# Layer 0 of a graph-and-attention network: key and value tiles from block 40 on, query tiles every 4.25 blocks

## The diff under test

The key and value chain starts at block 40 instead of 100, with a tile every 6.6 blocks instead of every 4 (tile 24: block 198 instead of 196). The query chain starts at block 212 instead of 222, with a tile every 4.25 blocks instead of every 4 (tile 24: block 314 instead of 318). No stage is added or dropped, and the distances between the stages of a tile stay.

```diff
@@ def plan()
     for t in range(T):
-        s = 100 + 4 * t
+        s = 40 + 33 * t // 5
         put("kv_project", t, s)
         put("kv_low", t, s + 2)
         put("kv_key", t, s + 4)
         put("kv_sum", t, s + 6)
-        s = 222 + 4 * t
+        s = 212 + 17 * t // 4
         put("query", t, s)
         put("query_low", t, s + 2)
         put("query_key", t, s + 4)
```

## The program it belongs to

```python
# graph step: N = 3125 rows, 256 columns, E = 100000 edges
vals = support[edge_col] * edge_w[:, None]
output = jax.ops.segment_sum(vals, edge_row, num_segments=N)
# mixer: linear attention with 8 heads of 32
q, k, v = jnp.split(jnp.einsum('nfc,oc->nfo', x, Wqkv), 3, axis=-1)
q = elu(q) + 1.0
k = elu(k) + 1.0
kv = jnp.einsum('nshd,nshm->nhmd', k, v)
ksum = jnp.sum(k, axis=1)
z = 1.0 / (jnp.einsum('nlhd,nhd->nlh', q, ksum) + EPS_ATTN)
t = jnp.einsum('nlhd,nhmd,nlh->nlhm', q, kv, z)
x1 = layer_norm(t + x, ln1_g, ln1_b)
```

## Baseline

| | before |
|---|---|
| time, median of 3 | 2011.76 us (2010.64 to 2012.35) |
| the profiled execution's own time | 2012.43 us |
| its span | 2010.6 us |
| mean granted TensorE clock | 0.872 of full speed |
| TensorE matmul busy | 1605.5 us (80%) |
| VectorE busy | 1109.7 us (55%) |
| GpSimd busy | 825.2 us (41%) |
| ScalarE busy | 783.8 us (39%) |
| GpSimd's 488 gathers | 473.0 us, 969 ns each |

### Profiler output for the unedited kernel

The page is one execution under the profiler, slowest core; times in us unless marked ns, Lnnn a source line. Parts: engine busy times, 40 slices in busy tenths (PEclk is TensorE's granted clock), DMA queues, the critical chain, the costliest instruction groups (busy, mean ns, idle before and its releaser), DMA issues. The chain is left out here.

```text
span 2010.6 us, 31038 instructions
## 1 busy us (share of the span) xinstructions
PE 1605.5 (80%) x8723; PEld 1324.6 (66%) x8724; DVE 1109.7 (55%) x2613; ACT 783.8 (39%) x2489; POOL 825.2 (41%) x996
## 2 busy tenths in 40 slices
PE   4879699958889887648999999944776919986993
PEld 3757377647768755547999999932443519985883
DVE  6887866688885554773322232338992173443222
ACT  4259287727776666302332222211221204440110
POOL 1577656656666775003333333311544600002551
PEclk9879699969999997558999999977995559996997
DMA  4134422433356335161111111133422301222444
GB/s 144 55 97 102 81 81 87 81 75 87 96 175 176 105 104 78 35 220 32 34 34 34 35 36 35 34 120 112 131 69 48 84 8 73 94 115 82 141 153 156
DMA packets 96383, 177.79 MB, mean 88 GB/s; under 512 B 20211, under 2 KB 64737, under 8 KB 96036
## 3 DMA queue, kind: packets, MB, share of 16 engines
q0 software_dynamic: 37440, 104.85, 20.2%
q1 hardware_dynamic: 57614, 70.62, 10.5%
q10 hardware_dynamic: 1238, 1.23, 0.2%
HBM read 140.57 MB, written 37.91 MB: 89 GB/s over the span
## 5 line engine op out<-in xcount | busy, mean ns | idle before, releaser
L508 POOL DMA_INDIRECT g_rows<-support,g_idx x488 | 473.0, 969 | 238.9 <-issue 124.5
L980 PE MATMUL bank<-g_rows,g_hot 128*128 128x256 f32 x976 | 300.6, 426 | 87.6 <-DVE g_acc L736 49.5
L980 PEld LDWEIGHTS bank<-g_rows,g_hot 128*128 128x128 f32 x976 | 183.4, 208 | 158.1 <-issue 108.0
L736 DVE TENSOR_TENSOR g_acc<-g_acc,bank 128x256 f32 x488 | 204.3, 419 | 139.0 <-PE bank L980 87.9
L1295 ACT ACTIVATE ex_hs<-bank,ex_b 128x128 f32<-128x128 f32 x456 | 124.1, 383 | 323.6 <-PE bank L1219 323.6
L1219 PEld LDWEIGHTS bank<-ex_xt,ex_w 128*128 128x128 f32 x1824 | 214.0, 193 | 4.7 <-DVE ex_xt L1308 0.9
L1219 PE MATMUL bank<-ex_xt,ex_w 128*128 128x128 f32 x1824 | 214.5, 276 | 1.2 <-DVE ex_xt L1308 1.2
L1359 PE MATMUL bank<-ffn_w,ex_hs 128*128 x912 | 206.1, 379 | 0.0
L550 ACT ACTIVATE g_hot<-g_hot,g_recw 128x128 f32<-128x128 f32 x488 | 159.1, 393 | 86.0 <-DVE g_hot L730 85.9
L1359 PEld LDWEIGHTS bank<-ffn_w,ex_hs 128*128 128x128 f32 x912 | 168.9, 190 | 20.6
L936 PE MATMUL bank<-ffn_w 128*128 128x272 f32 (+1 forms) x640 | 160.6, 395 | 18.8 <-ACT ffn_w L560 18.6
(11 more groups left out here) (341 smaller groups left out, 2680.1 us busy)
## 6 DMA issues: line engine op xcount, KB each, us to landing
ffn_w<-in_f_w SPq DMA_DIRECT2D x16, 1024.0 KB, 11.8
hidden<-rt_ht SPq DMA_DIRECT2D x25, 512.0 KB, 2.6
f_wd<-in_f_wd SPq DMA_DIRECT2D x8, 1024.0 KB, 5.8
g_rows<-support,g_idx POOLq DMA_INDIRECT x488, 2.8
cmb0y<-results SPq DMA_DIRECT2D x10, 640.0 KB, 9.6
graph<-pr_gr SPq DMA_DIRECT2D x25, 132.0 KB, 1.7
support<-g_td SPq DMA_DIRECT2D x25, 128.0 KB, 1.7
normed<-rt_xs SPq DMA_DIRECT2D x25, 128.0 KB, 1.7
```

The source lines that it names most:

```text
L508: pool.indirect_dma_start(out=rows[j % RING][:, :], out_offset=None, in_=d.support, in_offset=bass.IndirectOffsetOnAxis(ap=idx[:, j:j + 1] ...
L736: dve.tensor_tensor(a, a, out_bank[j % 6].unsqueeze(1), ALU.add).then_inc(s_add, 1)
L980: pe.matmul(out_bank[j % 6], hot[j // EB % 3][:, j % EB, :], rows[j % RING][:, :], start=True, stop=True).then_inc(s_sum, 1)
```

## A guess before measuring

Two engines were taken to bound the loop in turns, TensorE once key and value tiles joined, with VectorE rank steps starving TensorE between. Terms -23 + 12 + 1 = -10 us gave 2002 us, range 1988 to 2013.

## Measured

New time over old: 1.0057, so slower.

| | before | after |
|---|---|---|
| time, median of 5 | 2011.10 us (2009.99 to 2012.35) | 2022.53 us (2021.23 to 2024.04) |
| ratio to before, 95% interval | | 1.0057 (1.0042 to 1.0071) |
| the profiled execution's own time | 2012.43 us | 2022.42 us |
| its span | 2010.6 us | 2020.6 us |
| mean granted TensorE clock | 0.872 | 0.874 |

What follows compares the result with a forecast made beforehand.

Steps and rivals of the forecast that it cites:

- The stretch that key and value tiles leave: Blocks 108 to 203: TensorE's cost for tiles falls from 0.60 to 0.36 us a block, saving 23 us.
- The early stretch: Blocks 40 to 81: 0.36 us a block added against 0.08 of slack, 12 us lost.
- The rank step: Blocks 82 to 107: two to three more tiles fall mostly into TensorE's idle time, costing some 1 us of VectorE.
- The queries: VectorE bounds both the rank step and the queries' stretch, so tiles moved between them bring about nothing.
- The rival: Before block 82, ScalarE delays weights and key chain: early loss 25 to 30 us, about 2019 us total; chance slower 0.14.

Runs made afterwards that it cites:

- the run with tiles in step: The changed kernel with key and value tiles 10 to 23 every 7 blocks from block 104 (last at 200): 2022.39 us.

## Looking back

### Why the prediction was wrong

The forecast was 2002 us, 10 us faster; measured were 2022.53 us, 11.4 us slower. The forecast's sum was -23 us for the stretch that the key and value tiles thin out in, +12 for the stretch where they arrive, +1 for a rank step between, 0 for the queries. By the start of an instruction that VectorE runs at every eighth block of the loop, the measured terms are -6.5, +8.5, +4.2 and +3.6, with +1.3 between blocks 200 and 208 that the forecast had no term for and +0.3 before block 40. Point by point:

- **The stretch that key and value tiles leave (blocks 104 to 200): this step failed.** The forecast took TensorE as the bound there and its cost for the tiles down from 0.60 to 0.36 us a block, so 0.24 us a block and 23 us in all. It measured 6.5 us (148.8 to 142.4 us), all of it before block 152; from there to block 200 the stretch took 75.9 us before and 76.3 after. **Main cause: the new tile numbers put the key tiles right beside the edge permutation's batches in ScalarE's program.** A batch comes every 7 blocks and a tile now every 6.6, so an unlucky neighbourhood lasts for many tiles; at every 4 blocks it changed from tile to tile. By the plan, five tiles in a row (first ScalarE stage at blocks 147 to 174) stand one or two blocks ahead of a batch's weighing. ScalarE then waits for a projection (up to 7.6 us) with a ready batch standing behind it, and TensorE waits for that batch's weights: 15.3 us between 250 and 400 us, 4.5 before. What shows it: placing this permutation's matmuls two blocks later, with everything else as changed, brought 2007.46 us, and blocks 152 to 200 fell from 76.3 to 61.6 us; with 14 tiles set every 7 blocks, like the batches, moving them by three blocks, from just beside to clear of the batches, brought 2001.55 us for 2022.39 (the last tile moved by one block); one block the other way brought 2084.93 us. In the first two the whole stretch takes 127.8 and 120.7 us. With the tiles clear it is 28.1 us shorter than before the change, so a gain of the forecast's size was to be had; the order took most of it.
- **A second neighbourhood costs the first half of the same stretch.** Where the weighing stands just ahead of the tile's stage, VectorE waits for the tile's value, up to 3.9 us each time. Blocks 104 to 152 take 66.1 us after the change, 66.2 with the matmuls placed later (14.5 us of that wait between 250 and 400 us) and 59.3 with the tiles clear (1.0 us of it). No run removes this wait alone.
- **The early stretch (blocks 40 to 80), forecast 12 us lost:** measured 8.5. TensorE is full there (39.65 of 40 us, with 27 gathers for 32). The mechanism held, the size was too high by 3.5 us.
- **The rank step (blocks 82 to 107), forecast 1 us lost:** 4.2 us, block 80 being 8.8 us late and block 104 13.0. VectorE's busy time between the two grew by 1.0 us (38.89 to 39.90 us), as the forecast had it, but its idle time by 3.1. TensorE waited there once 4.9 us for a tile's VectorE stage, which it did not before. Whether that wait is the cause was not tested.
- **The queries, forecast no change:** with the query line alone changed the kernel took 2015.26 us against 2011.62, 3.6 us more, of which 3.5 between blocks 208 and 240. Five tiles' attention stages run on VectorE from 398 to 462 us for three before, where the rank step already holds it. The forecast expected that moving them costs nothing; the wider spacing ought to return their cost, but from block 240 to 312 the loop takes 104.7 us before and 104.6 after. Why that pace does not follow the spacing stays open.
- **The rival named** ScalarE's weights and TensorE waiting for them, the right mechanism in the wrong place: it was laid into the early stretch, because ScalarE is busy 40 of 40 us there. Between 145 and 205 us TensorE's matmuls waited 4.3 us for the weights before and 0.6 after. It struck where ScalarE was less busy (25.30 us of 40 from 320 to 360 us). Here it was not a full engine that made the weights late, but what stood ahead of them in its program.

The error behind the failed step: the forecast priced stages by their time on TensorE and did not ask what stands next to what in the other engines' programs. The plan's distances are counted in blocks. Between a batch's mask and its matmuls lie five blocks, in which ScalarE needs 5 us for the weights alone; between a tile's projection and its ScalarE stage lie two. When TensorE runs several waiting blocks at once (six in 2.75 us), such a distance is little time. The Trainium skill (Trainium Architecture — The Big Picture, Inside one NeuronCore) says that each engine runs its own instruction stream and meets the others only at semaphores. The trace agrees, and shows the other side of it: ScalarE stood 7.57 us at a semaphore while the batch behind it was ready.

The loss has its own multiplier in the clock: behind the two of these waits that were looked at the permutation's eight matmuls took 4.0 and 3.8 us for 2.0, as the granted clock had fallen to the lower of its two levels (1.2 of 2.4 GHz; 0.50 of full from 324 to 328 us, after a wait of 3.66 us). How much of the loss is the clock's was not separated from the waits.

### What to carry to other kernels

Where several periodic chains are woven into one loop, check their periods against each other before the totals: two nearly equal periods (7 and 6.6 blocks) hold one relative position for many rounds, good or bad, and the same work at the same spacing ranged from 2001.6 to 2084.9 us here. A stage that waits for another engine did worst one block ahead of long work that was ready (2084.9 us), better right behind it (2022.4), and best three blocks behind it (2001.6): leave blocks between. The stretch in which no engine was full and the clock sank was a circle of waits. Where you find one like it, list who waits for whom there, and move one link by a block or two before removing work.

### What the runs showed that was not expected

- One block's shift of 14 tiles costs 62.5 us (2084.93 against 2022.39 us), 4.5 us a tile, more than the 1.5 to 4 us that were expected of a stall.
- TensorE, once let go, ran six waiting blocks in 2.75 us (1.25 us a block is the pace of the gathers), so a distance counted in blocks protected ScalarE's 5 us of weighing much less than the pace of the loop suggests.
- Two traces agree to 0.1 us at every eighth block as long as their programs do (the whole change and its key and value line alone, from block 40 to block 200). Not every pair does: the run with tiles in step was 1.2 us ahead of the whole change at block 40, where the programs are still the same. So read how a difference grows from block to block, and not the difference itself; and as the milestone instruction wanders against the loop by up to 2 us (11.4, 9.7 and 11.3 us late between blocks 240 and 312), trust a step only where it stays.
